# Node tables with all relations of a node in one row, stored in four runs

**Profile.** How to read it: one execution, slowest core, us unless ns; L and a number is a source line. 1 busy time by engine, 2 the same in 40 slices (tenths; PEclk the granted TensorE clock), 3 DMA queues, 4 the chain that set the end, 5 groups by cost and what they waited for, 6 DMA issues and landing times. The chain is left out here.

```text
span 3326.1 us, 36087 instructions
## 1 busy us (share of the span) xinstructions
PE 1747.5 (53%) x9674; PEld 1449.9 (44%) x9674; DVE 1828.4 (55%) x4829; ACT 1569.8 (47%) x3049; POOL 2075.0 (62%) x2157
## 2 busy tenths in 40 slices
PE   1255666765566666633333335346656553456554
PEld 1154565655344444423333334335545433346443
DVE  5767687868587777731111115244655642555646
ACT  1154664652399888710000002356667613657655
POOL 2566777770077777747777771777777037777760
PEclk9666766667788888866565657678778866778787
DMA  3532333332322222211121132444444034444430
GB/s 88 109 86 66 78 82 73 85 78 60 107 60 53 54 53 53 54 49 53 53 52 53 52 49 79 133 128 131 129 130 127 15 109 133 129 126 134 129 110 20
DMA packets 176188, 279.84 MB, mean 84 GB/s; under 512 B 52270, under 2 KB 105767, under 8 KB 176001
## 3 DMA queue, kind: packets, MB, share of 16 engines
q0 software_dynamic: 82784, 199.15, 23.3%
q1 hardware_dynamic: 92379, 76.79, 8.7%
q10 hardware_dynamic: 838, 1.60, 0.2%
HBM read 253.00 MB, written 25.19 MB: 84 GB/s over the span
## 5 line engine op out<-in xcount | busy, mean ns | idle before, releaser
L1345 POOL DMA_INDIRECT A<-tab,A x832 | 789.5, 949 | 458.9 <-issue 252.9
L1553 POOL DMA_INDIRECT A<-tab,i x832 | 796.0, 957 | 446.8 <-issue 253.0
L1378 PE MATMUL ps<-A 128*128 128x128 f32 x1664 | 346.8, 393 | 516.1 <-DMA A<-tab,A 510.9
L721 POOL DMA_INDIRECT A<-tab,A x465 | 468.0, 1006 | 221.3 <-issue 138.6
L1378 PEld LDWEIGHTS ps<-A 128*128 128x128 f32 x1664 | 320.2, 295 | 551.7 <-issue 551.7
L1686 DVE TENSOR_TENSOR A<-A,ps 128x1024 f32<-128x1024 f32 x104 | 126.9, 1220 | 482.7 <-DMA A<-tab,i 472.1
L1623 PE MATMUL ps<-A 128*128 x1664 | 277.2, 336 | 153.8 <-ACT A L1573 153.1
L1641 PE MATMUL ps<-A 128*128 128x132 f32 x1664 | 285.0, 340 | 132.7 <-ACT A L1590 110.0
L1641 PEld LDWEIGHTS ps<-A 128*128 128x128 f32 x1664 | 262.6, 244 | 176.0 <-issue 175.6
L1623 PEld LDWEIGHTS ps<-A 128*128 128x128 f32 x1664 | 263.6, 249 | 166.9 <-issue 164.1
L1400 DVE TENSOR_SCALAR A<-iota_row,A 128x128 f32<-128x128 f32 x416 | 88.6, 299 | 432.7 <-PE ps L1378 419.9
(11 more groups left out here) (421 smaller groups left out, 3320.2 us busy)
## 6 DMA issues: line engine op xcount, KB each, us to landing
A<-dl_dram SPq DMA_DIRECT2D x104, 256.0 KB
A<-tab,A POOLq DMA_INDIRECT x1297, 2.5
hid<-dl_dram SPq DMA_DIRECT2D x59, 256.0 KB, 3.4
A<-tab,i POOLq DMA_INDIRECT x832, 2.8
tab<-A SPq DMA_DIRECT2D x5, 768.0 KB, 8.4
A<-tab SPq DMA_DIRECT2D x9, 384.0 KB, 6.4
tab<-A SPq DMA_DIRECT2D x2, 1536.0 KB, 5.9
tab<-A SPq DMA_DIRECT2D x5, 512.0 KB, 7.1
```

The source lines that it names most:

```text
L721: g.indirect_dma_start(out=ring_b[n % NR0][:, k, 0:WA0], out_offset=None, in_=tab0, in_offset=bass.IndirectOffsetOnAxis(ap=i0[:, s:s + 1], ...
L1345: g.indirect_dma_start(out=rows_b[n % 4][:, k, :], out_offset=None, in_=table, in_offset=bass.IndirectOffsetOnAxis(ap=idx[:, s:s + 1], axis=0)
L1378: last = pe.matmul(psf[:, ds(tiles[k], P)], oh_b[n % 2][:, k * P:(k + 1) * P], rows_b[n % 4][:, k, :], start=False, stop=False, skip_group ...
L1553: g.indirect_dma_start(out=rows_b[n % NROW][:, k, :], out_offset=None, in_=tab3, in_offset=bass.IndirectOffsetOnAxis(ap=i3[:, s:s + 1], ax ...
```

**Timings so far.**

| | us |
|---|---|
| median of 3 runs | 3326.21 (3325.96 to 3327.96) |
| profiled execution, its span | 3327.93, 3326.1 |
| layer 0: stores are issued | 88.54 to 104.06 (nine) |
| layer 0: edge stage begins | 111.4 |
| layer 1: stores are issued | 879.78 to 907.20 (fifteen) |
| layer 1: edge stage begins | 910.7 |
| GpSimd in 111.4 to 780 | 468.0 busy, 465 gathers |
| GpSimd in 911 to 1450 | 394.9 busy, 416 gathers |

**Computes.**

```python
h = relu(layernorm(x))
# layer 0: attention with 4 heads, 3 relations, softmax over the edges of a destination and itself
for r in range(3):
    hr = (h @ W[r]).reshape(N, 4, 32)
    a_s, a_d = (hr * att_src[r]).sum(-1), (hr * att_dst[r]).sum(-1)
    score = leaky_relu(a_s[src] + a_d[dst], 0.2)        # where edge_type_3 == r
    alpha = segment_softmax(score, dst)
    out += softmax(rel_w)[r] * (segment_sum(alpha * hr[src], dst) + bias[r])
# layer 1: 5 relations, Wr = sum_k A[r, k] B[k]
out = h @ W0.T
for r in range(5):
    out += segment_sum(where(edge_type_5 == r, (h @ Wr.T)[src], 0), dst)
# layer 2: normalised sum over neighbours; layer 3: two attention convolutions without relations
```

**Modification.** Before, tab0 and tab1 were stacked by relation: row = relation x NP + node. Now row = node x relations + relation, so all relations of a node are contiguous, and a node tile is stored by one DMA with rows of 3 x 136 or 5 x 128 numbers. A row of tab0 grows from 132 to 136 numbers (WN0), as the 4 numbers that were left out are stored too. The indices of the gathers follow. The runs of quads, which all node stages use, go from 3 to 4: tiles 0 to 3, 4 to 11, 12 to 19 and 20 to 24.

```diff
-        tab0 = dram("tab0", [NREL * NP, WA0])
-        tab1 = dram("tab1", [NRAT * NP, D])
+        tab0 = dram("tab0", [NP * NREL, WN0])
+        tab1 = dram("tab1", [NP * NRAT, D])
...
-                do(v.scalar_tensor_tensor(I0f[0:RW0], t3f, float(NP), srcf, ALU.mult, ALU.add))
+                do(v.scalar_tensor_tensor(I0f[0:RW0], srcf, float(NREL), t3f, ALU.mult, ALU.add))
...
-        RUNS = ((0, 3), (3, 5), (5, 7))
+        RUNS = ((0, 1), (1, 3), (3, 5), (5, 7))
...
         def l0_table_sp(sp, s_st, tiles):
-            for r in range(NREL):
-                store_rows(sp, s_st, tab0[r * NP:(r + 1) * NP, :], HN[:, :, r, :], tiles, WA0)
+            store_rows(sp, s_st, tab0.rearrange("(n r) w -> n (r w)", r=NREL), HNf, tiles, NC0)
             if tiles[-1] == NT - 1:
-                sp.wait_ge(s_st, 16 * len(RUNS) * NREL)
+                sp.wait_ge(s_st, 16 * len(RUNS))
...
-                            g.indirect_dma_start(out=ring_b[n % NR0][:, k, 0:WA0], out_offset=None, in_=tab0,
+                            g.indirect_dma_start(out=ring_b[n % NR0][:, k, 0:WN0], out_offset=None, in_=tab0,
...
-                            sp.dma_start(HB[r][:, a0:a1, :], tab0[r * NP + a0 * P:r * NP + a1 * P, 0:D].rearrange("(t p) w -> p t w", p=P)
+                            sp.dma_start(HB[r][:, a0:a1, :], tab0.rearrange("(t p r) w -> p t r w", p=P, r=NREL)[:, a0:a1, r, 0:D]
...
-                        do(v.scalar_tensor_tensor(I1f[0:RB], t5f, float(NP), srcf, ALU.mult, ALU.add))
+                        do(v.scalar_tensor_tensor(I1f[0:RB], srcf, float(NRAT), t5f, ALU.mult, ALU.add))
...
         def l1_table_sp(sp, s_st, tiles):
-            for r in range(NRAT):
-                store_rows(sp, s_st, tab1[r * NP:(r + 1) * NP, :], T1[:, :, r * D:(r + 1) * D], tiles, D)
+            store_rows(sp, s_st, tab1.rearrange("(n r) w -> n (r w)", r=NRAT), T1, tiles, NRAT * D)
             if tiles[-1] == NT - 1:
-                sp.wait_ge(s_st, 16 * len(RUNS) * NRAT)
+                sp.wait_ge(s_st, 16 * len(RUNS))
```

**Outcome.** The edit hardly moved the run time (-0.34%).

The kernel became faster: 3318.32 us median (3312.26 to 3320.05, 7 runs) against 3327.96 us (3325.96 to 3331.3, 7 runs). The medians are 9.6 us apart. The ratio is 0.9966 with a 95% interval of 0.9955 to 0.9978, which makes 11 us gained, between 7 and 15. The profiled execution has a span of 3317.3 us, 8.8 less than before.

What follows compares the result with a forecast made beforehand. The prediction took the kernel, where changed, as bound by node-table stores that the next stage's gathers await. About 6 us in layer 0 and 5 in layer 1, 11 gained, gave 3315 us, range 3309 to 3321.

Steps and rivals of the forecast that it cites:

- The stores end the node stage: Node stages: next gathers wait behind a barrier for the last store; would start about 6 us earlier in layer 0, 5 in layer 1.
- the early first run: Node stages, layers 0 and 1: the change lets the first 4 tiles go some 6 and 10 us earlier.
- 1 to 2 us to the landing of each last store: Last stores, layers 0 and 1: added to 4.4 and 6.1 us because some of the run before is still in flight.
- The 7 us that were to be left at 274 GB/s: Gain left, about 7 us, had the wide rows only the 274 GB/s that layer 1 showed before the change.
- the forecast's own prices: Store landing: 345 KB/us behind some 1.4 us, from two stores with 1,024 B rows; last stores 4.4 and 6.1 us by themselves.
- SyncE no longer spends 15.5 us on issuing: Layer 0 stores: with fewer stores SyncE is spared 15.5 us of issuing; the last store leaves once its tiles are ready.
- The gathers become no cheaper: Gathers: GpSimd spends 0.95 us on one whatever the stride; 16 B more per row of layer 0 are hidden.
- The feared 20 ns on each of 881 gathers: Gathers, slower case: wider stride costs 20 ns each, 18 us against the 11 gained, time 3333 us; chance of slower 0.05.
- Both gains reach the end in full: After the barrier, layers 0 and 1: about 6 and 5 us arrive whole, as it holds all engines and nothing behind is shortened.
- The sum: Whole kernel: 11 us gained, about 6 in layer 0 and 5 in layer 1.

**Why the prediction was right about the time, and where a step failed.**

**The stores end the node stage: right, and the main cause of the gain.** The forecast was that the next stage's gathers wait for the last store, and that wide rows and fewer stores bring the gathers forward by 6 us in layer 0 and 5 in layer 1. The wait from the last result to the next stage fell from 13.0 to 5.6 us in layer 0 and from 13.0 to 6.3 in layer 1. The main cause is the width of the rows: with the DMA engines reported as full, stores moved 229 to 252 GB/s in rows of 528 B and 285 in rows of 512 B, but 372 and 390 in rows of 1,632 and 2,560 B. With wide rows alone, in the three runs of before, the kernel kept the whole gain (ratio 0.9966, waits 6.2 and 6.8 us). With the four runs alone and narrow rows it gained 0.14% (waits 9.7 and 10.3 us). The forecast counted the early first run among the things that bring the gain; with wide rows it added 0.6 and 0.5 us at most. The 7.4 us of layer 0 is the most that was seen: with the same node stage and extra matmuls in a later stage the wait was 7.9 us instead of 5.6, with a load of program code among the stores and, by the DMA share of 0.07 in the last 2 us, about one of 16 DMA engines late at the end.

The forecast added 1 to 2 us to the landing of each last store, for the run still in flight. Layer 0's store of 1,020 KB, priced at 4.4 us by itself, landed in 5.2, 0.8 more; layer 1's of 1,600 KB, priced at 6.1, landed in 5.8. There the addition was not needed, and layer 1 gained 6.7 us instead of 5. The 7 us that were to be left at 274 GB/s do not follow from the forecast's own prices, which give about 8 to 9; no run moved wide rows at that rate.

The Trainium skill, page "DMA: Bandwidth & Descriptors", section "Specifications", gives 512 B as the smallest transfer for line rate. Layer 1's rows of 512 B meet that and moved 285 GB/s where rows five times as wide moved 390; the measurement decides. The same page, section "How a descriptor splits into AXI transactions", says that a descriptor is cut into pieces of 256 B plus a leftover, and that one which does not begin on a multiple of 256 B is fetched from the multiple below, so that the unused bytes ahead of its start cost time as well. The trace agrees in direction: the 528 B rows (2 pieces and 16 B, most not so aligned) moved 229 to 252 GB/s, less than the 512 B rows with 285. No run here changed the alignment alone, so in layer 0 its part is not told apart from that of the width; in layer 1 both widths are whole multiples of 512 B, and the width alone is left.

**SyncE no longer spends 15.5 us on issuing: a misreading, and not a reason.** The forecast counted 15.5 us of issuing in layer 0 as time that the change saves. They run from the first of nine issues to the end of the last, with the time between them; read the same way, the four stores after span 16.6 us, though each took only 0.36 to 0.38 us to issue. Nor was issuing the limit: with wide rows cut into 13 stores, layer 1 still waited only 6.6 us.

**The gathers become no cheaper: right.** 465 gathers of layer 0 kept GpSimd busy for 468.0 us before and 468.5 after, and the 416 of layer 1 had a median of 0.945 us in both. (The 0.95 us that the forecast gave for every gather is layer 1's first; layer 0's first took 1.16 us, and its mean was 1.01.) The feared 20 ns on each of 881 gathers, which would have made the kernel slower than before, did not come.

**Both gains reach the end in full: this step failed for layer 0.** Layer 0's edge stage began 6.4 us earlier in the profiled execution and ended 2.2 us earlier; it took 680.0 us instead of 675.7. Layer 1's gain did arrive: its edge stage began 8.8 us earlier, and the span ended 8.8 us earlier. 3.6 of the 4.2 us that layer 0 lost lie in one of the chunks into which VectorE's scans divide the stage, 58.4 us instead of 54.8, in which the same matmuls ran at a mean granted clock of 0.55 instead of 0.62. The stage is thus not of one length. The forecast took what follows the barrier as a block that only moves; the rises of the clock do not move with it.

The new table alone does not make it long. With the same table and gathers, and wide rows cut into more stores, the chunk took 50.4 us at a clock of 0.71, and the stage 674.3, less than before. The lengths go with the time at the lower level (1.2 GHz) after the matmuls that sum by destination begin: about 6 us in the first group of these sums at 50.4, 8 at 54.8, 16 at 58.4. The Trainium skill, page "TensorE: Matmul & The Clock Gate", section "What's actually happening", says that "the default state is throttled, and activity releases the throttle". The trace agrees in that the clock is at its lower level when the sums begin and rises while TensorE is busy; but it does so 24 us behind the chunk's start in the kernel before and about 32 in the kernel after, with the same work ahead of it. What decides this is open. Extra matmuls in TensorE's pauses ahead of the sums did not settle it: the clock was back at 0.50 when the sums began, and the chunk took 58.4 us again. All three profiles with narrow stores have 54.7 to 54.8 us there, and the four with wide ones 58.4, 58.3, 50.4 and 58.4, too few to say whether the earlier start or the new table has a part in it.

**The sum.** Expected were 11 us, and 11 were measured (7 to 15; the medians are 9.6 apart). That they agree is in part luck. In the two profiled executions the waits of the node stages gave 14.1 us, 1.0 went in a later last result of layer 0, and 4.2 were given back in its edge stage at a lower clock, which leaves 8.8. These are one execution of each kernel, and the others scatter over as much: 7.8 us after the change (3312.26 to 3320.05), and 5.3 and 13.7 before it in two comparisons. So how much the edge stage gives back on average is not known.

**What to carry to other kernels.**

Where an engine waits for a store, look at the share and the GB/s of the DMA engines in that stretch: where they were full at a low rate, as here, wider contiguous rows brought the gain, an earlier start less than half of it, and splitting the wide stores up again lost nothing in layer 1. A layout in which everything that belongs to a row index lies side by side gave such rows here, at no cost to gathers that take one piece of it. What a stage gains ahead of a long phase of matmuls with pauses is not sure to arrive: compare the length of the later stage and its granted clock before it is counted.

**What the runs showed of the hardware.**

- DMA engines reported as full moved 229 to 252 GB/s in rows of 528 B, 285 in rows of 512 B, 372 in rows of 1,632 B and 390 in rows of 2,560 B.
- A store's issue on SyncE took 0.36 us for each of a few large stores, and up to 3.5 us where nine or fifteen narrow ones followed each other. It looks like a wait for room inside the issue, which no run tested by itself.
- One chunk of matmuls with pauses took 50.4, 54.8 or 58.4 us with the same instructions, by when the granted clock rose.
- Matmuls of zeros put into TensorE's pauses brought the granted clock to 1.00 there, but it was back at 0.50 when the sums began 4 us later, and nothing was gained: the edge stage took 683.4 us instead of 680.0.
- The same stores of layer 0 were waited for 5.6 us in one profile and 7.9 in another (the kernel after, without and with extra matmuls in a later stage). In the second a code load of one packet (0.02 MB) ran among the stores, and for the last 2 us the DMA share was 0.07, about one of 16 engines; in the first the load came after them. Only the coincidence is shown.
